# Every third low half of the weights is subtracted by GpSimd instead of VectorE

## The chip, the cores and the metric

The kernel runs on one core of one Trainium2 chip. The metric is the device time of one execution in microseconds (us); the median of three runs stands for a version. In the profile the engines are PE (TensorE, matmuls), PEld (its weight loads), DVE (VectorE), ACT (ScalarE), POOL (GpSimd) and SP (SyncE).

## The reference

A mixture of experts for 512 samples of 64 positions with 768 features. The input `x` is 100.7 MB; the weights of 4 gate heads, 8 experts and 4 output heads are 33 MB and are read twice.

```python
mask = x.sum(-1) != 0
scores = jnp.where(mask, jnp.einsum('bld,d->bl', x, aw), -jnp.inf)
p = jax.nn.softmax(scores, axis=-1)
feature = jnp.einsum('bl,bld->bd', p, x)
g_h = jax.nn.relu(jnp.einsum('bd,hdk->bhk', feature, gW1) + gb1)
g_all = jax.nn.softmax(jnp.einsum('bhk,hke->bhe', g_h, gW2) + gb2, axis=-1)
gate = g_all[jnp.arange(b), D]
h1 = relu((jnp.einsum('bd,edk->ebk', feature, eW1) + eb1[:, None]) * inv1[:, None] + bn1_b[:, None])
h2 = relu((jnp.einsum('ebk,eko->ebo', h1, eW2) + eb2[:, None]) * inv2[:, None] + bn2_b[:, None])
rep = jnp.einsum('be,ebo->bo', gate, h2)
out = (jnp.einsum('bo,hoc->bhc', rep, hW) + hb)[jnp.arange(b), D]
return jax.nn.softmax(out, axis=-1)
```

## The kernel before

The program is written by hand: each engine has its own instruction list in a fixed order, and semaphores tie the lists together. It has two kinds of work that run side by side.

The first is the reading of `x`, in 32 rounds of 3 MB. SP loads them into a ring of four rounds (`xring`). For each round VectorE multiplies eight tiles with `aw` and sums them (`prod_out`, line 680), ScalarE sums the plain rows for the mask (`copy_out`, line 457), a softmax follows, and TensorE adds the weighted rows to the features (line 1034). The first 16 rounds run alone; they give the features of the first 256 samples (chunk 0). The other 16 rounds run beside the second kind of work.

That second kind is the experts, for chunk 0 and then for chunk 1 of 256 samples. Each weight matrix is cut into units of 128 partitions x 1152 numbers (three blocks of 128 rows by 384 columns). There are 112 units in the order `g` (gate layer), then for each expert `a`, `b` (first layer) and `c` (second layer); the loop variable `s` or `u` counts them, and one pass of it is a slot. For 106 of them, the split units, the product is made of two halves of the weight: ScalarE rounds the unit to `whi` (`split_hi`, line 442), VectorE forms `wlo = wraw - whi` (`split_lo`, line 668), and TensorE computes hi x hi, hi x lo and lo x hi (lines 947 to 949, and 954 to 957 for the wide units of chunk 1, where two of these share a matmul). The other six are the second layers of the first three experts of chunk 0, which aren't split. ScalarE and VectorE split unit `s + 2` in slot `s`. `SPLITS[u]` is the running number of a split unit, 1 to 106.

GpSimd does almost nothing but issue the weight loads, in the order of the units. A raw unit lies in one of four buffers (`wraw`, `RAW = 4`), so the load of a split unit waits until the low half of the split unit four before it has been formed, for then the buffer has been read for the last time:

```python
pool.wait_ge(lo_ready, SPLITS[u] - RAW)
pool.dma_start(wraw[:, raw_slot(u), :, :], src).then_inc(w_loaded[raw_slot(u)], 16)
```

`whi` and `wlo` have three buffers each (`SPLIT = 3`): ScalarE rounds a unit into `whi` only after TensorE has done with the unit three before. VectorE's list in a slot holds besides the scoring of its share of a round the split of the expert's hidden layer (`h_hi`, `h_lo`, lines 758, 760, 736) and the sum over experts (lines 771, 775).

Of the kernel before, what the change touches and what calls it, by code (L numbers as in the profile page):

```python
# [5 lines left out]
F32 = mybir.dt.float32  # L6
# [3 lines left out]
ALU = mybir.AluOpType  # L10
# [12 lines left out]
RAW = 4  # L23
SPLIT = 3
AHEAD = 2
# [13 lines left out]
def rec_kernel(nc, x, D, aw, gW1, gb1, gW2, gb2, eW1, eb1, bn1_g, bn1_b, eW2, eb2, bn2_g, bn2_b, hW, hb, out):  # L39
# [16 lines left out]
    with ExitStack() as ctx:  # L56
        def sb(name, shape, dt=F32):
            return ctx.enter_context(nc.sbuf_tensor(name, shape, dt))
# [4 lines left out]
        def sem(name):  # L63
            return ctx.enter_context(nc.semaphore(name))
# [14 lines left out]
        SLOTS = len(UNITS)  # L79
        PANEL_AT = {p: n for n, p in enumerate(PANELS)}  # L80

        def is_native(c, q):
            return c == 0 and q < NATIVE
# [7 lines left out]
        def is_split(u):  # L91
            c, kind, q, _ = UNITS[u]
            return kind != "c" or not is_native(c, q)


        SPLITS = []
        for u in range(SLOTS):
            SPLITS.append((SPLITS[-1] if SPLITS else 0) + is_split(u))
        SPLIT_UNITS = [u for u in range(SLOTS) if is_split(u)]

        def raw_slot(u):
            return (SPLITS[u] - 1) % RAW

        def split_slot(u):
            return (SPLITS[u] - 1) % SPLIT
# [96 lines left out]
        wraw = sb("wraw", [P, RAW, KU, UNIT_COLS])  # L202
        whi = sb("whi", [P, SPLIT, KU, UNIT_COLS], F32R)
        wlo = sb("wlo", [P, SPLIT, KU, UNIT_COLS], F32R)
# [88 lines left out]

        hi_ready = sem("hi_ready")
        lo_ready = sem("lo_ready")
        half_used = sem("half_used")
        z_ready = sem("z_ready")
        z_read = sem("z_read")
# [27 lines left out]
        def x_count(r):  # L326
            return 16 * (r // RING_ROUNDS + 1)
# [30 lines left out]
        @block.sync  # L358
        def _(sp):
            def load_round(r):  # L360
                if r == FIRST_ROUNDS:

                    for u in range(AHEAD):
                        sp.wait_ge(w_loaded[u], 16)
                if r >= RING_ROUNDS:

                    sp.wait_ge(feat_added, r + 1 - RING_ROUNDS)
                for j in range(CG):
                    rr, jj = divmod(r * CG + j - IN_FLIGHT, CG)
                    if rr >= 0:  # L370
                        sp.wait_ge(x_loaded[rr % RING_ROUNDS][jj], x_count(rr))
                    b, rb = divmod(r, BLOCK_ROUNDS)
                    sp.dma_start(x_in[:, r % RING_ROUNDS, j, :, :],
                                 x_v[b, rb, :, j, :, :]).then_inc(x_loaded[r % RING_ROUNDS][j], 16)

            for r in range(ROUNDS):
                load_round(r)

            sp.wait_ge(out_ready, NCH)
            sp.dma_start(out.rearrange("(b p) c -> p b c", p=P), out_sb[:, :, :]).then_inc(stored, 16)  # L380
            sp.wait_ge(stored, 16)

        @block.gpsimd
        def _(pool):
            nc.gpsimd.memset(ident[:, :], 0.0).then_inc(ident_zero, 1)
            pool.wait_ge(ident_zero, 1)
            nc.gpsimd.affine_select(out=ident[:, :], in_=ident[:, :], compare_op=ALU.not_equal, fill=1.0,
                                    base=0, pattern=[[-1, P]], channel_multiplier=1).then_inc(ident_ready, 1)


            pool.wait_ge(zeroed, 1)
            pool.wait_ge(scored, 2)
            for a, at, src in ((0, 0, eb1), (0, N1, bn1_g), (0, 2 * N1, eb2), (1, 0, bn1_b), (1, N1, bn2_g),
                               (1, N1 + N2, bn2_b), (1, N1 + 2 * N2, gb1)):
                src = src.rearrange("e (m p) -> (e m) p", p=P)
                pool.dma_start(prm_rows[at:at + src.shape[0], a, :], src).then_inc(prm_loaded, 16)

            pool.dma_start(D_i.bitcast(I32), D.rearrange("(b p) -> b p", p=P)).then_inc(prm_loaded, 16)
            pool.dma_start(gW2_rows, gW2.rearrange("h (m p) e -> (h m) (p e)", p=P)).then_inc(prm_loaded, 16)
            pool.dma_start(hW_rows, hW.rearrange("h (m p) c -> (h m) (p c)", p=P)).then_inc(prm_loaded, 16)  # L400
            pool.dma_start(gb2_bc[:, :, :], gb2.partition_broadcast(P)).then_inc(prm_loaded, 16)
            pool.dma_start(hb_bc[:, :, :], hb.partition_broadcast(P)).then_inc(prm_loaded, 16)

            for u in range(SLOTS):
                c, kind, q, half = UNITS[u]
                if u in (0, 2):

                    r = FIRST_ROUNDS - 1
                    pool.wait_ge(x_loaded[r % RING_ROUNDS][CG - 2 if u == 0 else CG - 1], x_count(r))
                ks = slice(KU * half, KU * half + KU)  # L410
                if kind == "g":
                    src = gW1_v[q, :, ks, :]
                elif kind == "c":
                    src = eW2_v[q, :, ks, :]
                else:
                    cols = UNIT_COLS * (kind == "b")
                    src = eW1_v[q, :, ks, cols:cols + UNIT_COLS]
                if is_split(u):
                    if SPLITS[u] > RAW:

                        pool.wait_ge(lo_ready, SPLITS[u] - RAW)
                    pool.dma_start(wraw[:, raw_slot(u), :, :], src).then_inc(w_loaded[raw_slot(u)], 16)  # L422
                else:
                    if q == 0:

                        pool.wait_ge(logits_ready, 1)
                    else:
                        wait_unit_used(pool, unit_of(c, "c", q - 1, half))
                    pool.dma_start(w2raw[:, half, :, :], src).then_inc(w2_loaded[half], 16)

        @block.scalar
        def _(act):
            act.dma_start(aw_bc[:, :], aw.partition_broadcast(P)).then_inc(aw_loaded, 16)

            def split_hi(u):
# [3 lines left out]
                if SPLITS[u] > SPLIT:  # L439

                    wait_unit_used(act, SPLIT_UNITS[SPLITS[u] - 1 - SPLIT])
                nc.scalar.activation(whi[:, split_slot(u), :, :], wraw[:, raw_slot(u), :, :],  # L442
# [202 lines left out]
        def _(dve):  # L645
# [16 lines left out]
            dve.wait_ge(preset, 1)  # L662

            def split_lo(u):
                if u >= SLOTS or not is_split(u):
                    return
                dve.wait_ge(hi_ready, SPLITS[u])
                nc.vector.tensor_tensor(wlo[:, split_slot(u), :, :], wraw[:, raw_slot(u), :, :],  # L668
                                        whi[:, split_slot(u), :, :].bitcast(F32), ALU.subtract).then_inc(lo_ready, 1)
# [275 lines left out]
        def _(pe):  # L945
# [27 lines left out]
            def unit(u):  # L973
                c, kind, q, half = UNITS[u]
                panel = u // 2
                if is_split(u):
                    pe.wait_ge(lo_ready, SPLITS[u])
                    if kind == "c":
                        pe.wait_ge(h1_ready, h1_count(c, q, half))
                        a_hi, a_lo = h1_hi, h1_lo  # L980
                    else:
                        a_hi, a_lo = feat_hi[:, c, :, :], feat_lo[:, c, :, :]
                    slot = split_slot(u)
                else:
                    wait_loaded(pe, u)
                for m in range(MT):
                    bank = banks[:, bank_of(panel, m), :]
                    z = bank[:, 0:CHUNK]
                    cols = slice(P * m, P * m + P)
                    if half == 0:  # L990
                        wait_bank(panel, m)
                    for k in range(KU):
                        kk = KU * half + k
                        if is_wide(panel):
                            last = wide_products(bank, whi[:, slot, k, cols], wlo[:, slot, k, cols], feat[:, c, kk, :, :],
                                                 kk == 0, kk == KT - 1)
                        elif is_split(u):
                            last = products(z, whi[:, slot, k, cols], wlo[:, slot, k, cols], a_hi[:, kk, :],
                                            a_lo[:, kk, :], kk == 0, kk == KT - 1)
                        else:  # L1000
                            if m == 0:
                                pe.wait_ge(z_read, tiles(panel_of(c, "ab"[half], q), k))
                            last = nc.tensor.matmul(z, w2raw[:, half, k, cols], h1[:, kk, :], start=(kk == 0),  # L1003
                                                    stop=(kk == KT - 1))
                    if half == 1:
                        last.then_inc(z_ready, 1)
                if half == 0:
                    last.then_inc(half_used, 1)
# [194 lines left out]
```

## Time and profile before

| | |
|---|---|
| runs | 584.88 us median of 3 (584.25 to 585.24) |
| span of the profiled execution, first to last instruction | 581.4 us |
| the same against the median of the runs | 3.5 us less |
| TensorE busy | 515.3 us, 89% of the span |
| VectorE busy | 479.8 us, 83% |
| ScalarE busy | 460.1 us, 79% |
| GpSimd busy | 88.6 us, 15% |
| bytes read from HBM | 167 MB |

The profile is of one execution, and its span starts with the first instruction and ends with the last; what the runs' time has beyond it lies ahead of the first and behind the last one. Busy shares are means over stages with different limits: `x` alone up to about 145 us, both kinds of work together up to about 360 us, experts alone from there.

### The profile page before, as it was taken

The numbers are of one execution on the slowest core, as the hardware profiler recorded it, in microseconds if no ns is written. First come the engines' busy times: TensorE is split into PE (matmuls) and PEld (weight loads), VectorE is DVE, ScalarE is ACT, GpSimd is POOL, SyncE is SP. The second block draws the span as 40 slices with busy tenths as digits, with TensorE's granted clock in tenths as the row PEclk, the third lists the DMA queues.
The fourth block names the chain that finished last, engine by engine and source line by source line (L and its number), as shares of the span: only waits on it lengthen the run. The fifth ranks groups of instructions, "written<-read, shape, count | busy, mean of one in ns | idle before, by whom it ended". The sixth has DMA issues, their size and how long they took to land.

```text
span 581.4 us, 10779 instructions
## 1 busy us (share of the span) xinstructions
PE 515.3 (89%) x3974; PEld 407.1 (70%) x3974; DVE 479.8 (83%) x917; ACT 460.1 (79%) x959; POOL 88.6 (15%) x130
## 2 busy tenths in 40 slices
PE   0476556879999999999999999999999999999995
PEld 0111112335987888878888888889889998999894
DVE  6899998998998897979999999664477686768673
ACT  5899999897999788988999899655566666666662
POOL 3100000002113020211121211112212222222200
PEclk9967888589999999999999999999999999999999
DMA  8999999998999999999999974545546756575620
GB/s 313 377 400 403 402 399 402 401 394 331 407 389 398 385 391 393 390 393 391 362 340 369 377 268 123 173 144 164 166 139 187 208 167 195 166 211 165 193 82 0
DMA packets 52053, 168.02 MB, mean 289 GB/s; under 512 B 4629, under 2 KB 4757, under 8 KB 52001
## 3 DMA queue, kind: packets, MB, share of 16 engines
q1 hardware_dynamic: 35344, 100.68, 45.2%
q0 software_dynamic: 16512, 66.27, 34.7%
q8 instruction: 31, 0.51, 0.4%
q10 hardware_dynamic: 144, 0.39, 0.2%
q14 instruction: 22, 0.17, 0.1%
HBM read 167.32 MB, written 0.00 MB: 288 GB/s over the span
## 4 chain that ended last, share of the span: by engine, by line
PE 49%; DMA 30%; DVE 14%; issue 5%; ACT 2%; SPq 0%; POOL 0%; DVEq 0%; ACTq 0%
DMA xring<-in_r_x_dram 29%; PE banks L957 9%; PE banks L947 8%; PE banks L949 8%; PE banks L948 8%; DVE prod_out L680 6%; PE banks L956 5%; DVE wlo L668 4%; PE banks L1034 4%; PE banks L1003 3%; PE banks L954 2%; PE banks L955 1%; DMA wraw<-in_L_rec_gW_dram 1%; DVE h L771 1%; ACT copy_out L457 1%
## 5 line engine op out<-in xcount | busy, mean ns | idle before, releaser
L680 DVE CUSTOM_DVE_ANT_0 prod_out<-xring,aw_bc 128x768 bf16<-128x768 f32 x256 | 233.3, 948 | 8.6 <-DMA xring<-in_r_x_dram 7.0
L457 ACT ACTIVATE copy_out<-xring 128x768 bf16<-128x768 f32 x256 | 212.8, 833 | 11.4 <-DMA xring<-in_r_x_dram 10.4
L668 DVE TENSOR_TENSOR wlo<-wraw,whi 128x1152 fp32r<-128x1152 f32 x106 | 142.6, 1351 | 32.9 <-ACT whi L442 32.8
L442 ACT ACTIVATE whi<-wraw 128x1152 fp32r<-128x1152 f32 x106 | 122.8, 1159 | 49.6 <-PE banks L949 27.2
L947 PE MATMUL banks<-feat,whi 128*128 128x256 f32 x432 | 124.6, 288 | 1.9 <-ACT h L499 0.6
L949 PE MATMUL banks<-feat,wlo 128*128 128x256 f32 x432 | 122.2, 283 | 0.0
L948 PE MATMUL banks<-feat,whi 128*128 128x256 f32 x432 | 122.1, 283 | 0.0
L1034 PE MATMUL banks<-xring,pwin 128*32 128x384 f32 (+1 forms) x1024 | 112.6, 579 | 9.6 <-ACT pwin L475 9.6
L422 POOL DMA_DIRECT2D wraw<-in_L_rec_eW_dram x90 | 68.5, 761 | 246.0 <-DVE wlo L668 240.1
L957 PE MATMUL banks<-feat,whi 128*128 128x512 f32 x240 | 86.4, 396 | 0.0
L947 PEld LDWEIGHTS banks<-feat,whi 128*128 128x128 f32 x432 | 82.8, 192 | 2.9 <-ACT w2raw L501 1.0
L948 PEld LDWEIGHTS banks<-feat,whi 128*128 128x128 f32 x432 | 82.8, 192 | 0.0
L949 PEld LDWEIGHTS banks<-feat,wlo 128*128 128x128 f32 x432 | 82.7, 191 | 0.0
L1034 PEld LDWEIGHTS banks<-xring,pwin 128*32 128x32 f32 x1024 | 32.0, 124 | 60.2 <-issue 44.8
L947 PE MATMUL banks<-h_hi,whi 128*128 128x256 f32 x234 | 67.1, 287 | 2.3 <-DVE h_lo L736 1.5
L956 PE MATMUL banks<-feat,wlo 128*128 128x256 f32 x240 | 67.3, 280 | 0.0
L948 PE MATMUL banks<-h_lo,whi 128*128 128x256 f32 x234 | 66.2, 283 | 0.0
L949 PE MATMUL banks<-h_hi,wlo 128*128 128x256 f32 x234 | 66.1, 283 | 0.0
L499 ACT ACTIVATE h<-banks,bias,scale 128x256 f32<-128x256 f32 x96 | 51.6, 557 | 16.6 <-PE banks L949 15.4
L957 PEld LDWEIGHTS banks<-feat,whi 128*128 128x128 f32 x240 | 45.2, 188 | 8.5
L457 ACT ACTIVATION_READ_ACCUMULATOR copy_out<-xring 128x1 f32 x256 | 48.1, 188 | 0.0
L947 PEld LDWEIGHTS banks<-h_hi,whi 128*128 128x128 f32 x234 | 44.8, 191 | 3.5 <-issue 2.3
(118 smaller groups left out, 565.6 us busy)
## 6 DMA issues: line engine op xcount, KB each, us to landing
xring<-in_r_x_dram SPq DMA_DIRECT2D x128, 768.0 KB, 8.5
wraw<-in_L_rec_eW_dram POOLq DMA_DIRECT2D x90, 576.0 KB, 5.1
wraw<-in_L_rec_gW_dram POOLq DMA_DIRECT2D x16, 576.0 KB, 4.8
w2raw<-in_L_rec_eW_dram POOLq DMA_DIRECT2D x6, 576.0 KB, 8.4
aw_bc<-in_L_rec_aw_dram ACTq DMA_DIRECT2D x1, 384.0 KB, 5.4
w2raw<-in_L_rec_gW_dram POOLq DMA_DIRECT2D x1, 48.0 KB, 5.5
h<-in_L_rec_eb_dram POOLq DMA_DIRECT2D x1, 24.0 KB, 5.3
h<-in_L_rec_bn_g_dram POOLq DMA_DIRECT2D x1, 24.0 KB, 5.1
```

What stands on the lines that cost most here:

```text
L422: pool.dma_start(wraw[:, raw_slot(u), :, :], src).then_inc(w_loaded[raw_slot(u)], 16)
L442: nc.scalar.activation(whi[:, split_slot(u), :, :], wraw[:, raw_slot(u), :, :], ACT.Copy).then_inc(hi_ready, 1)
L457: nc.scalar.activation(copy_out[:, t % 2, :], x_in[:, r % RING_ROUNDS, j, i, :], ACT.Copy, accum_out=rowsum[:, r % 2, t:t + 1]).then_inc(s ...
L499: ins = nc.scalar.activation(dest, src, ACT.Relu, bias=bias[:, col:col + 1], scale=scale[:, col:col + 1])
L668: nc.vector.tensor_tensor(wlo[:, split_slot(u), :, :], wraw[:, raw_slot(u), :, :], whi[:, split_slot(u), :, :].bitcast(F32), ALU.subtract) ...
L680: nc.vector.tensor_tensor_reduce(out=prod_out[:, t % 2, :], in0=x_in[:, r % RING_ROUNDS, j, i, :], in1=aw_bc[:, :], scale=1.0, scalar=0.0, ...
L947: nc.tensor.matmul(psum_tile, w_hi, a_hi, start=first, stop=False)
L948: nc.tensor.matmul(psum_tile, w_hi, a_lo, start=False, stop=False)
L949: return nc.tensor.matmul(psum_tile, w_lo, a_hi, start=False, stop=last)
L956: nc.tensor.matmul(bank[:, 0:CHUNK], w_lo, a[:, 0, :], start=False, stop=False)
L957: return nc.tensor.matmul(bank, w_hi, both, start=False, stop=last)
L1034: last = nc.tensor.matmul(feat_ps[32 * j:32 * j + 32, half, 0:DM // 2 + half], pwin[:, 2 * j + i, at:at + 32], xring[:, r % RING_ROUNDS, j, i,
```

## The change

A split unit whose running number is a multiple of three (and that isn't among the first four units) gets its low half from GpSimd; VectorE leaves it out. The operation, its operands and its buffers are the same. These are the numbers 6, 9, ..., 105, 34 of the 106. GpSimd does the subtraction of unit `u` in its own list right behind the issue of the load of unit `u + 2`. A second semaphore, `pool_lo_ready`, counts GpSimd's low halves, and whoever needs a low half waits for both counts (`wait_lo`).

```diff
+        def is_pool(u):
+
+            return is_split(u) and u >= RAW and SPLITS[u] % 3 == 0
...
+        def wait_lo(eng, u):
+
+            if POOL_SPLITS[u]:
+                eng.wait_ge(pool_lo_ready, POOL_SPLITS[u])
+            eng.wait_ge(lo_ready, SPLITS[u] - POOL_SPLITS[u])
...
+            def split_lo(u):
+                if u < 0 or not is_pool(u):
+                    return
+                pool.wait_ge(hi_ready, SPLITS[u])
+                nc.gpsimd.tensor_tensor(wlo[:, split_slot(u), :, :], wraw[:, raw_slot(u), :, :],
+                                        whi[:, split_slot(u), :, :].bitcast(F32), ALU.subtract).then_inc(pool_lo_ready, 1)
+
             for u in range(SLOTS):
...
-                        pool.wait_ge(lo_ready, SPLITS[u] - RAW)
+                        wait_lo(pool, SPLIT_UNITS[SPLITS[u] - 1 - RAW])
...
+                split_lo(u - AHEAD)
...
-                if u >= SLOTS or not is_split(u):
+                if u >= SLOTS or not is_split(u) or is_pool(u):
                     return
                 dve.wait_ge(hi_ready, SPLITS[u])
...
-                    pe.wait_ge(lo_ready, SPLITS[u])
+                    wait_lo(pe, u)
```

GpSimd's list from the third native second layer (`w2raw`) to the end of the program, before: `wraw` is the raw unit that a load fills, and the loads stand there one behind the other, the last 48 of expert weights alone, each waiting for a low half of VectorE.

```order
L429 DMA w2raw<-in_L_rec_eW_dram 128x3x384 [waits half_used]
L429 DMA w2raw<-in_L_rec_eW_dram 128x3x384 [waits z_ready]
L422 DMA wraw<-in_L_rec_eW_dram 128x3x384 [waits lo_ready] x4
L429 DMA w2raw<-in_L_rec_eW_dram 128x3x384 [waits half_used]
L429 DMA w2raw<-in_L_rec_eW_dram 128x3x384 [waits z_ready]
L422 DMA wraw<-in_L_rec_eW_dram 128x3x384 [waits lo_ready] x30
L422 DMA wraw<-in_L_rec_gW_dram 128x1152 [waits lo_ready] x8
L422 DMA wraw<-in_L_rec_eW_dram 128x3x384 [waits lo_ready] x48
L56 UNCONDITIONAL_BRANCH
```

The same end of GpSimd's list in the change:

```order
L444 DMA wraw<-in_L_rec_eW_dram 128x3x384 [waits lo_ready,pool_lo_ready] x3
L423 TENSOR_TENSOR wlo<-wraw,whi 128x1152 [waits hi_ready]
L444 DMA wraw<-in_L_rec_eW_dram 128x3x384 [waits lo_ready,pool_lo_ready] x3
L423 TENSOR_TENSOR wlo<-wraw,whi 128x1152 [waits hi_ready]
L444 DMA wraw<-in_L_rec_eW_dram 128x3x384 [waits lo_ready,pool_lo_ready] x2
L423 TENSOR_TENSOR wlo<-wraw,whi 128x1152 [waits hi_ready]
L56 UNCONDITIONAL_BRANCH
```

A subtraction, which waits for ScalarE's high half, now stands between every three loads, and the loads behind it can't be issued before it.

VectorE's list near the last rounds of `x`, before: `prod_out` and `score` are the scoring of a tile, `h` and `rep` the sum over experts, `wlo` a low half (that of split unit 45 here).

```order
L771 TENSOR_TENSOR h<-h,turn_ps 128x768 [waits z_read,rep_added,gate_bc_ready]
L775 TENSOR_TENSOR rep<-rep,h 128x768 [waits gated_ready]
L680 ISA prod_out,score<-xring,aw_bc 128x768 [waits scored]
L680 ISA score 128x1
L695 TENSOR_REDUCE neg_max<-banks 8x2 [waits scores_turned]
L668 TENSOR_TENSOR wlo<-wraw,whi 128x1152 [waits hi_ready]
L680 ISA prod_out,score<-xring,aw_bc 128x768 [waits scored,x_loaded3_2]
```

The same place of VectorE's list in the change:

```order
L796 TENSOR_TENSOR h<-h,turn_ps 128x768 [waits z_read,rep_added,gate_bc_ready]
L800 TENSOR_TENSOR rep<-rep,h 128x768 [waits gated_ready]
L705 ISA prod_out,score<-xring,aw_bc 128x768 [waits scored]
L705 ISA score 128x1
L720 TENSOR_REDUCE neg_max<-banks 8x2 [waits scores_turned]
L705 ISA prod_out,score<-xring,aw_bc 128x768 [waits scored,x_loaded3_2]
```

The subtraction is gone from it, and the scoring goes straight on; nothing else on VectorE changes its place.

## Rows read from the trace of the kernel before

**Rows 1.** Busy time in three stretches (start:end us, length, each engine, clock, DMA).

```profile
175.00:266.00 91.00, 90.21 (x728) 73.79 (x726) 76.10 (x160) 79.50 (x181) 15.95 (x21) 1.00 1.03 392
266.00:359.00 93.00, 92.28 (x828) 78.39 (x827) 92.38 (x166) 87.63 (x187) 15.97 (x21) 1.00 0.90 329
375.00:560.00 185.00, 185.00 (x1313) 169.68 (x1312) 126.14 (x160) 116.91 (x167) 39.73 (x54) 1.00 0.58 174
```

**Rows 2.** Waits of TensorE, 145 to 575 us (total, times, longest).

```profile
PE banks L947 <- DVE h_lo L736: 1.5, 1, 1.5
PE banks L947 <- ACT h L499: 1.2, 2, 0.7
PE banks L947 <- ACT h L501: 0.5, 1, 0.5
PE banks L947 <- ACT w2raw L501: 0.5, 1, 0.5
PE turn_ps L1059 <- DVE gateT L845: 0.3, 1, 0.3
PE banks L947 <- DVE feat L712: 0.2, 1, 0.2
```

**Rows 3.** The chain that ended last, between 355 and 366 us.

```profile
358.16 0.95 DVE prod_out L680
...
359.12 0.20 DVE neg_max L695
...
359.56 0.29 ACT prob L464
...
363.39 0.46 ACT h L499
...
363.89 0.39 PE banks L947
```

**Rows 4.** VectorE's costliest groups between 266 and 359 us (busy, mean ns).

```profile
L680 DVE CUSTOM_DVE_ANT_0 prod_out<-xring,aw_bc 128x768 bf16<-128x768 f32 x51 | 46.6, 949 | 0.0
L668 DVE TENSOR_TENSOR wlo<-wraw,whi 128x1152 fp32r<-128x1152 f32 x21 | 28.3, 1348 | 0.9 <-ACT whi L442 0.9
L758 DVE CAST h_hi<-h 128x768 fp32r<-128x768 f32 x7 | 3.8, 549 | 0.0
```

**Rows 5.** Timeline: low halves 24 and 45, and TensorE's starts on them.

```profile
265.32 1.36 DVE L668 TENSOR_TENSOR wlo<-wraw,whi 128x1152 fp32r<-128x1152 f32 x1 [0.86 <-ACT whi L442]
...
274.08 0.37 PE L947 MATMUL banks<-feat,whi 128*128 128x256 f32 x1
...
359.24 1.34 DVE L668 TENSOR_TENSOR wlo<-wraw,whi 128x1152 fp32r<-128x1152 f32 x1
...
361.92 0.36 PE L947 MATMUL banks<-h_hi,whi 128*128 128x256 f32 x1
```

**Rows 6.** GpSimd's groups by shape (busy, mean ns, idle before).

```profile
L422 POOL DMA_DIRECT2D wraw<-in_L_rec_eW_dram x90 | 68.5, 761 | 246.0 <-DVE wlo L668 240.1 <-issue 6.0
...
L387 POOL TENSOR_SCALAR_AFFINE_SELECT ident<-ident 128x128 f32<-128x128 f32 x1 | 0.3, 284 | 0.2 <-POOL ident L385 0.2
L385 POOL MEMSET ident<- 128x128 f32 x1 | 0.2, 205 | 0.3 <-POOLq L1191 0.3
```

**Rows 7.** Weight loads: issue to landing, 266:359 us first, then 440:560 us.

```profile
DMA to landing us min/median/max: 4.3/7.4/8.3
...
DMA to landing us min/median/max: 4.2/4.4/6.5
```

**Rows 8.** Timeline, 454 to 475 us: loads 75, 78, 81, and their splits.

```profile
454.84 0.76 POOL L422 DMA_DIRECT2D wraw<-in_L_rec_eW_dram  x1 [3.54 <-DVE wlo L668]
...
463.14 0.76 POOL L422 DMA_DIRECT2D wraw<-in_L_rec_eW_dram  x1 [1.51 <-DVE wlo L668]
...
463.92 1.16 ACT L442 ACTIVATE whi<-wraw 128x1152 fp32r<-128x1152 f32 x1
...
466.82 2.62 DVE L668 TENSOR_TENSOR wlo<-wraw,whi 128x1152 fp32r<-128x1152 f32 x2
...
469.65 0.39 PE L954 MATMUL banks<-feat,whi 128*128 128x512 f32 x1
...
473.07 1.17 ACT L442 ACTIVATE whi<-wraw 128x1152 fp32r<-128x1152 f32 x1 [1.60 <-PE banks L957]
474.04 0.76 POOL L422 DMA_DIRECT2D wraw<-in_L_rec_eW_dram  x1 [3.54 <-DVE wlo L668]
```

More of the change, by code:

```diff
@@ L99, in rec_kernel @@
         SPLIT_UNITS = [u for u in range(SLOTS) if is_split(u)]
+        def is_pool(u):
+            return is_split(u) and u >= RAW and SPLITS[u] % 3 == 0
+        POOL_SPLITS = []
+        for u in range(SLOTS):
+            POOL_SPLITS.append((POOL_SPLITS[-1] if POOL_SPLITS else 0) + is_pool(u))
+        def wait_lo(eng, u):
+            if POOL_SPLITS[u]:
+                eng.wait_ge(pool_lo_ready, POOL_SPLITS[u])
+            eng.wait_ge(lo_ready, SPLITS[u] - POOL_SPLITS[u])
         def raw_slot(u):
@@ L295, in rec_kernel @@
         lo_ready = sem("lo_ready")
+        pool_lo_ready = sem("pool_lo_ready")
         half_used = sem("half_used")
@@ L429, in _ @@
                     pool.dma_start(w2raw[:, half, :, :], src).then_inc(w2_loaded[half], 16)
+                split_lo(u - AHEAD)
+            for u in range(SLOTS - AHEAD, SLOTS):
+                split_lo(u)
         @block.scalar
```

## The prediction

> **What bounds the kernel now.** I read three views in this order. First the busy time by stretches [rows 1]. From 175 us on TensorE is busy without a break: 90.2 of 91 us, 92.3 of 93, 185 of 185. Since the ends of matmuls are modelled, a busy TensorE alone proves little, so the second view is its waits [rows 2]: between 145 and 575 us they come to 1.5 + 1.2 + 0.5 + 0.5 + 0.3 + 0.2 = 4.2 us in all, the longest 1.5 us. From about 145 us on this kernel runs at the pace of TensorE's own instructions. The third is the chain that ended last, and here one must be careful. Just ahead of 363.9 us it passes through VectorE's scoring, a maximum, ScalarE's exponential and a bank read before it reaches TensorE [rows 3], and VectorE is busy 92.38 of the 93 us from 266 to 359 [rows 1]. One is tempted to read that VectorE bounds this stretch and that every microsecond taken from it is won. But TensorE loses well under a microsecond at each such place. VectorE is full there, and TensorE is full too: the two are matched. So work taken off VectorE can give back at most the few tenths for which TensorE waits, while work added to it has nowhere to go.
>
> How matched they are shows in the lead of the low halves. Low half 24 is ready at 265.32 + 1.36 = 266.68 us and TensorE begins on that unit at 274.08: a lead of 7.4 us. Low half 45 is ready at 360.58 and used at 361.92: 1.34 us [rows 5]. In 93 us VectorE falls back by 6 us against TensorE, and just doesn't stop it. Before 266 it idles 91 - 76.1 = 14.9 us and from 375 to 560 it idles 58.9 us [rows 1].
>
> **What is taken away.** Between 266 and 359 us VectorE forms 21 low halves at 1348 ns [rows 4]; a third, 7, go. That is 7 x 1.35 = 9.45 us of VectorE's time. They are the numbers 27 to 45. The other 27 of the 34 (6 to 24 before, 48 to 105 behind) lie where it idles anyway and are worth nothing by themselves.
>
> **What is added.** GpSimd gets 34 subtractions of 128x1152 with two inputs. The trace before has no such instruction on GpSimd, so I bound it by the two nearest rows [rows 6]. The memset of 128x128 takes 205 ns for 128 numbers in each partition; scaled to 1152 this is 205 x 9 = 1.85 us, with no input read at all: the lower end. The affine select reads one input and takes 284 ns: 284 x 9 = 2.56 us. If each of two inputs cost as much again, it would be 5.1 us: the upper end. I take 2.56 us, since the affine select is the nearer kind of work (it reads, computes and writes), and since its 284 ns hold a fixed part that scaling by nine counts nine times, which makes room for the second input. GpSimd has the time: 34 x 2.56 = 87 us beside 88.6 us busy of 581.
>
> The Trainium skill (GPSIMD Engine Reference, section 3.1) gives 4497 ns on GpSimd against 2293 ns on VectorE for an addition of 2048 fp32 numbers; scaled to 1152 that is an estimate of 2.5 us, which would leave the sum below as it is.
>
> **Does VectorE go on while GpSimd subtracts?** This decides the sign, and no row shows it: in the trace before GpSimd computes only in the first 1.5 us. The bounds: VectorE loses nothing, or it stands for the whole 2.56 us. In between, with a held share h, each moved low half changes VectorE's time by 2.56 h - 1.35, so the change is a loss as soon as h exceeds 0.53. What the rows do show is that VectorE's instructions there nearly all read two inputs from the memory they would share with GpSimd: scoring 46.6 and low halves 28.3 of 92 us, and that a subtraction reads its two inputs at 1348 / 1152 = 1.17 ns a pair, 0.59 ns for a number, while the cast with one input needs 549 / 768 = 0.71 ns for a number [rows 4]. VectorE thus already takes in numbers at its highest rate when it reads two inputs, and a neighbour that wants streams of its own could well take them from it. I take the held end, h = 1, as the likelier, and keep both.
>
> The Trainium skill (SBUF — State Buffer, section "Who interferes with whom") speaks plainly against the change: a VectorE instruction with two inputs in SBUF reads the second through an interface that it shares with GpSimd, and against a GpSimd instruction that reads SBUF, whichever starts second is blocked until the first is done. By that rule h is 1 here; by GpSimd's quiet trace it could be anything, and no run here shows it yet.
>
> **The sum, held.** VectorE loses 1.35 and stands 2.56 us for each of 7 low halves: 7 x 1.21 = +8.5 us between 266 and 359. Of that 0.6 us fit in its idle time and 1.3 us are what is left of the lead at low half 45. The other 6.5 us come out as waits of TensorE, which has no slack after it, as the later slots follow one another without a gap. Ahead of 266 us the 7 moved low halves add 8.5 us to VectorE, where it idles 14.9: I take nothing, at the most 3 us if they fall badly. After 375 us 1.21 us more in each third unit fit into its idle 58.9 us: nothing. So the span becomes 581.4 + 6.5 = 587.9, and against the median of the runs, 3.5 us above the span, 584.9 + 6.5 = **591.4 us**.
>
> **GpSimd's queue.** Each subtraction stands ahead of three loads, and it can start only when ScalarE has rounded its unit. At 454 to 475 us [rows 8]: high half 75 is done at 465.08, the subtraction would end at 467.7, and behind it comes load 78, which was issued at 463.14 and now goes at 467.7. With the usual 4.4 us to landing [rows 7] it arrives at 472.1, and ScalarE wants it at 473.07: 1.0 us to spare. Low half 75 itself would be ready at 467.7, TensorE wants it at 469.65. As a loop, subtraction to subtraction: 0.1 for the wait, 4.4 landing, 1.17 rounding, 0.1, 2.56, together 8.3 us, against (474.04 - 454.84) / 2 = 9.6 us for three units. It fits; it stops fitting when the subtraction takes 3.8 us. While `x` still loads, landing takes 7.4 us: 11.3 us against the 13.3 us that three of 21 units take in 93 us. So this queue costs nothing at 2.56 us, but its reserve is small.
>
> **The rivals.**
> - *VectorE isn't held.* For it: all instructions of GpSimd before ran without any visible cost. Then VectorE gains 9.45 us of idle time between 266 and 359, and TensorE gets back what it waits for on that side: the place at 363.9, of the two waits for that bank read that make 1.2 us the longer with 0.7 us [rows 2], at the most 2 us with what ScalarE gains in its turn. 584.9 - 0.7 = 584.2 us, from 582.9 to 585.3 with a late load here or there. Mostly no measurable change, in the better part of it faster. This is the case on the other side; it decides as soon as h is below 0.53.
> - *Held about half*, h from 0.3 to 0.8: 7 x (2.56 h - 1.35) is -4 to +4.9 us for VectorE, of which TensorE gets -1 to +3: 584 to 588 us.
> - *GpSimd is slow and its queue becomes the bound.* At 5.1 us the loop takes 10.9 us against 9.6 after 375 us, where the numbers 48 to 105 make 20 turns: +26 us; while `x` loads 13.9 against 13.3, 7 turns: +4. About 615 us. Against it: it needs twice the affine select's rate for the second input.
>
> **How the numbers follow.** Held 0.54, not held 0.28, half 0.10, slow queue 0.08. The held case by itself goes from 586 (subtraction of 1.85 us: 7 x 0.5 = 3.5, less 1.9) to 597 (3.4 us: 7 x 2.05 = 14.4, less 1.9). About 0.2% of the time, 1.2 us, is what a measurement here can tell from no change. Faster by more than that: 0.12 of the not held case, 0.02 of the half, 0.01 of the rest, together 0.15. Within it: 0.13 + 0.05 + 0.02 = 0.20. Slower: 0.65. The range from 583 to 598 takes in the held case with both of its ends and most of the other two, and leaves out the slow queue (0.08) and the best of the not held case (0.1).
>
> **What would show it.** Right: VectorE's `prod_out` and `wlo` last longer than 949 and 1348 ns on the mean between 266 and 360 us, by the time that a subtraction on GpSimd overlaps them; GpSimd's subtraction takes about 2.6 us; TensorE's waits in that stretch grow to 6 or 7 us, released by VectorE or by ScalarE behind it; after 375 us TensorE still has none. Wrong: VectorE's means stay and it shows some 9 us of idle time there (not held); or GpSimd's subtractions last 4 us and more and ScalarE's `whi` waits for landings of `wraw` (slow queue).

## The result and the profile after

The change makes the kernel slower: 596.34 us median (592.92 to 597.45, 4 runs) against 584.81 us (584.25 to 585.24, 4 runs), a ratio of 1.0182 with the interval [1.0161, 1.0204]. The medians differ by 11.5 us, the ratio says 10.6 us (9.4 to 11.9). The prediction had +6.5 us. The profiled execution of the change has a span of 594.7 us and ran 596.48 us.

The busy time of the same three stretches as in [rows 1] (start:end in us, length, then each engine's busy time):

```profile
175.00:266.00 91.00, 90.71 (x741) 73.46 (x734) 80.03 (x155) 80.39 (x184) 27.74 (x26) 1.00 1.03 391
266.00:359.00 93.00, 87.95 (x775) 75.16 (x774) 91.84 (x149) 82.36 (x174) 38.84 (x27) 1.00 0.87 319
...
375.00:560.00 185.00, 185.00 (x1323) 168.05 (x1323) 125.41 (x141) 115.21 (x167) 87.84 (x73) 0.99 0.52 170
```

From 266 to 359 us VectorE is still full, though every third subtraction has left it, and it does fewer instructions (149 after 166); TensorE has lost 4.3 us of its 92.28. From 375 us on TensorE is as full as before, but its granted clock has a mean of 0.99 there and not 1.00, which comes back below. The waits of TensorE from 145 us to the end (total, times, longest) say what it lost them to:

```profile
PE banks L972 <- ACT h L524: 7.5, 5, 2.5
PE banks L972 <- DVE h_lo L761: 2.0, 1, 2.0
PE banks L972 <- ACT h L526: 1.7, 1, 1.7
PE banks L1059 <- ACT pwin L500: 1.5, 1, 1.5
```

The first row answers to the 1.2 us of [rows 2], and all five waits lie between 266 and 375 us: +6.3 us. The next view, ScalarE's waits from 266 to 375 us, shows what stands behind that bank read; in the kernel before the same stretch has 3.4 us of it in three waits, the longest 2.0, so it has grown by 6.1 us:

```profile
ACT prob L489 <- DVE neg_max L720: 9.5, 5, 3.1
```

So the delay runs from VectorE's scoring over its maximum to ScalarE's exponential, and from there to the bank read (`h`, line 524) queued behind it. The chain that ended last shows one such place, start and length in us:

```profile
365.75 0.04 DVE rep L800
365.79 2.34 issue
368.13 0.94 DVE prod_out L705
...
369.09 0.21 DVE neg_max L720
...
369.53 0.29 ACT prob L489
...
373.36 0.46 ACT h L524
```

It is the path of [rows 3], with 2.34 us of "issue" behind the start of `rep`: time in which VectorE waited for nothing that the profile shows. VectorE's groups from 266 to 359 us (busy us, mean ns) tell where such time lies:

```profile
L705 DVE CUSTOM_DVE_ANT_0 prod_out<-xring,aw_bc 128x768 bf16<-128x768 f32 x47 | 47.5, 1050 | 0.0
L693 DVE TENSOR_TENSOR wlo<-wraw,whi 128x1152 fp32r<-128x1152 f32 x13 | 17.5, 1350 | 0.0
L800 DVE TENSOR_TENSOR rep<-rep,h 128x768 f32<-128x768 f32 x3 | 8.4, 2784 | 0.1
...
L711 DVE TENSOR_SCALAR penalty<-rowsum 128x8 f32<-128x8 f32 x6 | 5.9, 990 | 0.0
```

Against [rows 4] `prod_out` has gone from 949 to 1050 ns on the mean, and `wlo` hasn't moved. `rep` took 958 ns before and `penalty`, an instruction on eight numbers, 163 ns. A mean hides that few instructions carry the whole of it. GpSimd's timeline (start us, length us) has eight subtractions between 266 and 375 us:

```profile
267.75 3.38 POOL L423 TENSOR_TENSOR wlo<-wraw,whi 128x1152 fp32r<-128x1152 f32 x1 [5.70 <-ACT whi L467]
283.17 3.18 POOL L423 TENSOR_TENSOR wlo<-wraw,whi 128x1152 fp32r<-128x1152 f32 x1 [6.09 <-ACT whi L467]
295.05 2.67 POOL L423 TENSOR_TENSOR wlo<-wraw,whi 128x1152 fp32r<-128x1152 f32 x1 [1.59 <-ACT whi L467]
...
324.06 5.69 POOL L423 TENSOR_TENSOR wlo<-wraw,whi 128x1152 fp32r<-128x1152 f32 x1 [4.01 <-ACT whi L467]
336.06 2.67 POOL L423 TENSOR_TENSOR wlo<-wraw,whi 128x1152 fp32r<-128x1152 f32 x1 [1.33 <-ACT whi L467]
```

VectorE's timeline has one long instruction for each of the eight. Those that belong to the rows above, and the last `prod_out` ahead of the one at 327.14:

```profile
269.49 2.46 DVE L800 TENSOR_TENSOR rep<-rep,h 128x768 f32<-128x768 f32 x1
283.72 2.65 DVE L711 TENSOR_SCALAR penalty<-rowsum 128x8 f32<-128x8 f32 x1
295.07 3.47 DVE L705 CUSTOM_DVE_ANT_0 prod_out<-xring,aw_bc 128x768 bf16<-128x768 f32 x1
...
326.26 0.94 DVE L705 CUSTOM_DVE_ANT_0 prod_out<-xring,aw_bc 128x768 bf16<-128x768 f32 x1
327.14 2.64 DVE L711 TENSOR_SCALAR penalty<-rowsum 128x8 f32<-128x8 f32 x1
336.64 2.90 DVE L800 TENSOR_TENSOR rep<-rep,h 128x768 f32<-128x768 f32 x1
```

The `prod_out` that begins 0.02 us behind the subtraction at 295.05 lasts 3.47 us, 2.52 more than its neighbours: VectorE stands until GpSimd is done. The other way round, the subtraction at 324.06 takes 5.69 us, and the last 2.64 of them coincide with the long `penalty`; in the three microseconds ahead of that VectorE does one `prod_out` behind the other at 0.94 us each, and there GpSimd is the one that stands. The longer lengths of the eight on VectorE (the others are a `rep` of 2.99 at 310.08, a `prod_out` of 3.24 at 352.05 and a `rep` of 2.46 at 365.75) add up to 1.50 + 2.49 + 2.52 + 2.03 + 2.48 + 1.94 + 2.29 + 1.50 = 16.75 us.

On GpSimd itself the page has 34 subtractions (count, busy us, mean ns):

```profile
L423 POOL TENSOR_TENSOR wlo<-wraw,whi 128x1152 fp32r<-128x1152 f32 x34 | 97.7, 2872 | 144.9 <-ACT whi L467 144.9
```

An undisturbed one takes 2.66 to 2.68 us; the mean is larger because of those that had to wait for VectorE.

The waits of TensorE are not all that this stretch loses. ScalarE's rounding of one and the same split unit, number 25 and then number 49 (start us, length us; the kernel before first, then the change), shows by how much the work is late:

```profile
270.89 1.16 ACT L442 ACTIVATE whi<-wraw 128x1152 fp32r<-128x1152 f32 x1
372.56 1.16 ACT L442 ACTIVATE whi<-wraw 128x1152 fp32r<-128x1152 f32 x1 [0.57 <-PE banks L949]
...
273.20 1.16 ACT L467 ACTIVATE whi<-wraw 128x1152 fp32r<-128x1152 f32 x1
383.99 1.16 ACT L467 ACTIVATE whi<-wraw 128x1152 fp32r<-128x1152 f32 x1 [0.57 <-PE banks L974]
```

The change is 2.3 us late at unit 25 and 11.4 us late at unit 49, so it loses 9.1 us in between, 2.8 more than the waits grew by. Most of that is TensorE's clock. Behind the last of the five waits (2.46 us, until 373.86) the granted clock falls to half, 1.2 GHz instead of 2.4, for 3.4 us, and matmuls of one kind start 0.21 us apart instead of 0.12:

```profile
374.60:377.90 3.30, 3.30 (x18) 2.81 (x21) 2.44 (x6) 1.70 (x5) 0.76 (x1) 0.50 0.27 80
```

Half of 3.4 us is 1.7 us of matmul time. Behind a wait as long at 345.19 (2.47 us) the clock stays at 1.00, so the length of the wait alone doesn't decide it. In the kernel before it is 1.00 in all of this stretch. From unit 49 to the last one, 106, the change stays 11.4 us late.

### The profile page after: what moved, and what is told of

Read it like the earlier page. It is cut to its first block, busy times and chain, and to the rows that moved or that the text cites. A ratio compares the mean times of both kernels' runs of the same rounds, so it can differ in the third digit from the quotient of the medians.

```text
span 594.7 us, 10927 instructions
## 1 busy us (share of the span) xinstructions
PE 519.1 (87%) x3974; PEld 409.8 (69%) x3974; DVE 492.4 (83%) x883; ACT 459.6 (77%) x959; POOL 185.4 (31%) x164
## 4 chain that ended last, share of the span: by engine, by line
PE 50%; DVE 13%; issue 6%; ACT 2%; DMA 1%; ACTq 0%; POOL 0%; DVEq 0%
PE banks L982 9%; PE banks L972 8%; PE banks L974 8%; PE banks L973 8%; DVE prod_out L705 6%; PE banks L1059 5%; PE banks L981 4%; PE banks L1028 3%; DVE wlo L693 3%; PE banks L979 2%; DMA wraw<-in_L_rec_eW_dram 1%; DVE penalty L711 1%; ACT copy_out L482 1%; PE banks L980 1%; DVE h_hi L783 1%
## 5 line engine op out<-in xcount | busy, mean ns | idle before, releaser
L705 DVE CUSTOM_DVE_ANT_0 prod_out<-xring,aw_bc 128x768 bf16<-128x768 f32 x256 | 248.1, 1007 | 9.3 <-DMA xring<-in_r_x_dram 7.8
L482 ACT ACTIVATE copy_out<-xring 128x768 bf16<-128x768 f32 x256 | 212.7, 833 | 12.3 <-DMA xring<-in_r_x_dram 11.4
L423 POOL TENSOR_TENSOR wlo<-wraw,whi 128x1152 fp32r<-128x1152 f32 x34 | 97.7, 2872 | 144.9 <-ACT whi L467 144.9
L693 DVE TENSOR_TENSOR wlo<-wraw,whi 128x1152 fp32r<-128x1152 f32 x72 | 98.6, 1372 | 32.6 <-ACT whi L467 32.5
L1059 PE MATMUL banks<-xring,pwin 128*32 128x384 f32 (+1 forms) x1024 | 112.5, 579 | 10.6 <-ACT pwin L500 10.6
L972 PEld LDWEIGHTS banks<-feat,whi 128*128 128x128 f32 x432 | 82.8, 192 | 5.9 <-ACT h L524 3.1
L973 PEld LDWEIGHTS banks<-feat,whi 128*128 128x128 f32 x432 | 82.8, 192 | 0.0
L972 PE MATMUL banks<-h_hi,whi 128*128 128x256 f32 x234 | 68.4, 292 | 6.9 <-ACT h L524 4.9
L973 PE MATMUL banks<-h_lo,whi 128*128 128x256 f32 x234 | 67.5, 288 | 0.0
L974 PE MATMUL banks<-h_hi,wlo 128*128 128x256 f32 x234 | 67.5, 288 | 0.0
L761 DVE SCALAR_TENSOR_TENSOR h_lo<-h,h_hi 128x768 fp32r<-128x768 f32 x16 | 40.2, 2510 | 29.7 <-ACT h_hi L557 24.4
L444 POOL DMA_DIRECT2D wraw<-in_L_rec_gW_dram x16 | 8.6, 540 | 141.5 <-DMA xring<-in_r_x_dram 117.2
```

The source lines that it names most:

```text
L423: nc.gpsimd.tensor_tensor(wlo[:, split_slot(u), :, :], wraw[:, raw_slot(u), :, :], whi[:, split_slot(u), :, :].bitcast(F32), ALU.subtract) ...
L482: nc.scalar.activation(copy_out[:, t % 2, :], x_in[:, r % RING_ROUNDS, j, i, :], ACT.Copy, accum_out=rowsum[:, r % 2, t:t + 1]).then_inc(s ...
L705: nc.vector.tensor_tensor_reduce(out=prod_out[:, t % 2, :], in0=x_in[:, r % RING_ROUNDS, j, i, :], in1=aw_bc[:, :], scale=1.0, scalar=0.0, ...
L972: nc.tensor.matmul(psum_tile, w_hi, a_hi, start=first, stop=False)
L973: nc.tensor.matmul(psum_tile, w_hi, a_lo, start=False, stop=False)
L974: return nc.tensor.matmul(psum_tile, w_lo, a_hi, start=False, stop=last)
```

## The experiments

The theory is that VectorE stands while GpSimd subtracts. The rivals are that GpSimd's queue delays the weight loads behind a subtraction, and that the loss comes from some place that the prediction took for free. All kernels are edits of the change. The first four share one chip and 15 runs of the kernel before (583.81 us), the last four another and 35 runs (583.82 us).

**GpSimd as busy, without reading.** Three memsets of the same buffer, one behind the other, take the place of each subtraction. The low halves of 34 units are zero.

```diff
-                nc.gpsimd.tensor_tensor(wlo[...], wraw[...], whi[...], ALU.subtract).then_inc(pool_lo_ready, 1)
+                for n in range(3):
+                    ins = nc.gpsimd.memset(wlo[:, split_slot(u), :, :].bitcast(F32), 0.0)
+                    if n < 2:
+                        links[0] += 1
+                        ins.then_inc(link_pool, 1)
+                        pool.wait_ge(link_pool, links[0])
+                ins.then_inc(pool_lo_ready, 1)
```

> Three fills of the same wlo with zeros take the place of GpSimd's subtraction, each waiting for the one before: by the memset rows some 1.1 us each, together 3.3 us and more, so GpSimd is busy no shorter than in the change, its list has the same order, and the low halves come no earlier; but it reads nothing from memory. (The low halves of these 34 units are zero, so the output is another one.) Held theory (VectorE stands while GpSimd reads): nothing stands any more, VectorE keeps its 9.45 us between 266 and 359 us, 583 to 586 us. Queue theory (loads and low halves late behind GpSimd's arithmetic): as slow as the change or slower, 596 to 600 us.

585.65 us, ratio 1.0029 [1.0016, 1.0043]. The memsets from the page, and VectorE's groups from 266 to 359 us:

```profile
L426 POOL MEMSET wlo<- 128x1152 f32 x102 | 108.7, 1066 | 169.7 <-ACT whi L474 165.8
```

```profile
L712 DVE CUSTOM_DVE_ANT_0 prod_out<-xring,aw_bc 128x768 bf16<-128x768 f32 x52 | 47.3, 950 | 0.0
L700 DVE TENSOR_TENSOR wlo<-wraw,whi 128x1152 fp32r<-128x1152 f32 x14 | 18.9, 1352 | 1.9 <-ACT whi L474 1.9
...
L790 DVE CAST h_hi<-h 128x768 fp32r<-128x768 f32 x7 | 5.9, 838 | 0.0
...
L718 DVE TENSOR_SCALAR penalty<-rowsum 128x8 f32<-128x8 f32 x7 | 2.7, 379 | 0.0
```

GpSimd is busy 11 us longer than in the change, its queue is the same, and five sixths of the loss are gone. VectorE's instructions with two inputs have their old lengths. So the loss is not GpSimd's time in its queue; it needs the subtraction's reads. What grows are two instructions with one input, the cast from 549 to 838 ns and `penalty` from 163 to 379 ns.

**The subtraction one load later.** It stands behind the load of unit `u + 3`.

```diff
-                split_lo(u - AHEAD)
-            for u in range(SLOTS - AHEAD, SLOTS):
+                split_lo(u - AHEAD - 1)
+            for u in range(SLOTS - AHEAD - 1, SLOTS):
```

> GpSimd's subtraction of unit u stands behind the load of unit u + 3 instead of u + 2, so that only loads that need this very low half stand behind it. Held theory: the same number of subtractions holds VectorE as long, 594 to 598 us. Queue theory: the load that was needlessly late is on time again, 585 to 589 us.

594.48 us, ratio 1.0182 [1.0167, 1.0197]: no smaller than the change's. In its trace ScalarE's rounding of the units 25 and 49 lies 9.4 us further apart than in the kernel before (9.1 in the change). The queue as the main cause falls a second time.

**Only the units 27 to 45, and only those from 48 on.** The others stay on VectorE.

```diff
-            return is_split(u) and u >= RAW and SPLITS[u] % 3 == 0
+            return is_split(u) and u >= RAW and SPLITS[u] % 3 == 0 and 27 <= SPLITS[u] <= 45
```

> GpSimd takes only the seven low halves 27, 30, ... 45, where VectorE is full. Held theory: the 7 us of this stretch alone, 591 to 593 us. Queue theory: the queue is short by a fraction of a microsecond here and the loads land before they are wanted, so little: 585 to 588 us.

```diff
-            return is_split(u) and u >= RAW and SPLITS[u] % 3 == 0
+            return is_split(u) and u >= RAW and SPLITS[u] % 3 == 0 and SPLITS[u] >= 48
```

> GpSimd takes only the twenty low halves 48, 51, ... 105, where VectorE idles a third of the time. Held theory: VectorE stands as often, but in its idle time: 584 to 586 us. Queue theory: here a load has only 1.0 us to spare, which the measured 2.7 us and what precedes them use up in twenty turns: 588 to 592 us.

The seven units make 592.31 us, ratio 1.0145 [1.0125, 1.0166], +8.5 us (7.3 to 9.7). The first row of TensorE's waits has the very numbers of the whole change:

```profile
PE banks L972 <- ACT h L524: 7.5, 5, 2.5
```

The fallen clock is there as well: 0.50 from 372.9 to 376.3 us, behind the last of these waits. By ScalarE's rounding of the units 25 and 49 this kernel too loses 9.1 us in between.

The twenty units from 48 on make 585.45 us, ratio 1.0028 [1.0016, 1.0039], +1.6 us, although VectorE is held there each time. Its group from 440 to 560 us, 958 ns in the kernel before:

```profile
L761 DVE SCALAR_TENSOR_TENSOR h_lo<-h,h_hi 128x768 fp32r<-128x768 f32 x12 | 32.6, 2715 | 23.5 <-ACT h_hi L557 18.3 <-PE banks L982 5.3
```

Twelve times 1.76 us, and TensorE is busy all of the 185 us from 375 to 560: the same hold is free where VectorE has idle time. What is seen of the 1.6 us is 0.5 at the end: the `h_lo` before the last is held (2.71 us from 562.54 on), so the last one is late, and TensorE waits 2.0 us for it after 1.5 [rows 2]. The rest isn't located.

**A read of one input.** GpSimd copies `wraw` to `wlo`, so that the low halves of 34 units are the raw units.

```diff
-                nc.gpsimd.tensor_tensor(wlo[...], wraw[...], whi[...], ALU.subtract).then_inc(pool_lo_ready, 1)
+                nc.gpsimd.tensor_copy(wlo[:, split_slot(u), :, :], wraw[:, raw_slot(u), :, :]).then_inc(pool_lo_ready, 1)
```

> GpSimd copies wraw to wlo instead of subtracting: one input read from memory instead of two, all else as in the change. (The low half of these 34 units is the raw weight, so the output is another one.) If VectorE stands for as long as GpSimd reads, whatever number of inputs it reads, the two-input instructions of VectorE that meet a copy are stretched by its duration: the copy should take some 1.1 to 1.8 us (between the memset of 1.07 us that was measured and the affine select's rate), the moved low half costs -1.35 + 1.1 to 1.8 each, about nothing, and the time is that of the run without reads, 584 to 587 us, with prod_out above 950 ns on the mean. If only a second input of GpSimd collides, the same time, but with prod_out at 949 ns as before.

583.08 us, ratio 0.9975 [0.9961, 0.999]. The copies from the page, then VectorE's groups from 266 to 359 us:

```profile
L423 POOL CAST wlo<-wraw 128x1152 fp32r<-128x1152 f32 x34 | 52.2, 1536 | 164.1 <-ACT whi L466 164.1
```

```profile
L704 DVE CUSTOM_DVE_ANT_0 prod_out<-xring,aw_bc 128x768 bf16<-128x768 f32 x52 | 50.1, 1003 | 0.0
...
L784 DVE TENSOR_TENSOR h_lo<-h,h_hi 128x768 fp32r<-128x768 f32 x7 | 8.4, 1195 | 0.2
```

A read of one input holds VectorE too: `prod_out` 1003 after 949 ns, `h_lo` 1195 after 958. But an undisturbed copy takes 1.14 us, less than the 1.35 us that VectorE saves, and VectorE's idle time in this stretch grows from 0.6 to 2.8 us: the sign turns. It is the prediction's formula, 2.56 h - 1.35, with 1.14 in the place of 2.56.

**The relief without its price.** One load later, and GpSimd writes one number in each partition only. The low halves of 34 units are left as they were.

```diff
-                nc.gpsimd.tensor_tensor(wlo[...], wraw[...], whi[...], ALU.subtract).then_inc(pool_lo_ready, 1)
+                nc.gpsimd.memset(wlo[:, split_slot(u), 0, 0:1].bitcast(F32), 0.0).then_inc(pool_lo_ready, 1)
```

> Every third low half is left out by VectorE, and GpSimd writes one number per partition in its place (0.1 us), one load later than in the change, so that nothing is held and no load waits. (The low halves of these 34 units are left as they are, so the output is another one.) It is the most that any relief of VectorE by these units can bring. If TensorE and VectorE are matched between 266 and 359 us: 582.5 to 584.5 us against some 584 before, within 0.2% or little more. If VectorE bounds that stretch, as the chain of the kernel before suggests: 9.45 us less, capped by ScalarE's 87.6 busy us of 93, so 577 to 580 us.

582.84 us, ratio 0.9978 [0.9964, 0.9993], 1.3 us less. The stretch from 266 to 359 us:

```profile
266.00:359.00 93.00, 92.37 (x829) 78.47 (x828) 85.23 (x162) 88.15 (x189) 17.31 (x30) 1.00 0.91 332
```

VectorE has 7.8 us of idle time now, TensorE is as full as in [rows 1], and 1.3 us (0.4 to 2.1) is all that comes of it.

**Only the units 6 to 24, and the same one load later.** They tell whether the early part's loss is the hold or the queue.

```diff
-            return is_split(u) and u >= RAW and SPLITS[u] % 3 == 0
+            return is_split(u) and u >= RAW and SPLITS[u] % 3 == 0 and SPLITS[u] <= 24
```

> GpSimd takes only the seven low halves 6 to 24, in the order of the change. What the sums of the other two parts leave of the change is about 1.5 us. Hold: it comes from VectorE standing while it is nearly full between 145 and 175 us, and stays in the next run too. Queue: it comes from load 9, issued 6 us late behind subtraction 6, for which ScalarE waits 1.8 us: here 585.5 to 586.5 us.

> The same seven low halves, each one load later in GpSimd's list, so that load 9 isn't behind subtraction 6. Hold: as the run before, 585.5 to 586.5 us. Queue: 583.5 to 584.5 us, like the kernel before.

The first is 585.52 us, ratio 1.0031 [1.0014, 1.0047], +1.8 us; the second 584.48 us, ratio 1.0009 [0.9993, 1.0024], no difference shown. ScalarE's waits from 145 to 180 us in the first:

```profile
ACT whi L467 <- DMA wraw<-in_L_rec_eW_dram: 2.0, 1, 2.0
```

The same in the change is 1.8 us, and there GpSimd's timeline has its reason:

```profile
161.72 2.78 POOL L423 TENSOR_TENSOR wlo<-wraw,whi 128x1152 fp32r<-128x1152 f32 x1 [4.88 <-ACT whi L467]
164.45 1.56 POOL L444 DMA_DIRECT2D wraw<-in_L_rec_eW_dram  x2
```

Load 9, issued at 158.33 us in the kernel before, stands behind the subtraction of unit 6, which waits for ScalarE, and goes at 164.45. ScalarE waits 1.8 us for it to land and rounds the unit at 171.81, and TensorE waits 1.5 us for `pwin` behind it (fourth row of its waits above). One load later the order is turned:

```profile
161.10 0.78 POOL L444 DMA_DIRECT2D wraw<-in_L_rec_eW_dram  x1 [3.08 <-DVE wlo L693]
163.22 2.75 POOL L423 TENSOR_TENSOR wlo<-wraw,whi 128x1152 fp32r<-128x1152 f32 x1 [1.34 <-ACT whi L467]
```

and neither the wait for the landing nor the one for `pwin` is there. The memset kernel, which keeps the queue but not the hold, has both again (2.4 and 2.1 us) and a loss of 0.29%. The two intervals overlap, so that the queue is the cause here rests on the traces more than on the times. From ScalarE's rounding of split unit 7 to that of unit 10 it takes 12.2 us in the kernel before, 13.9 in the change, 14.1 with the units 6 to 24 alone and 14.5 with the memsets, but 12.0 in both kernels whose subtractions stand one load later.

The three parts alone come to 1.45 + 0.31 + 0.28 = 2.04%, a little more than the whole's 1.82%.

## Why the prediction was right or wrong

**TensorE and VectorE are matched.** Right. 7.8 us of free idle time on VectorE are worth 1.3 us; the prediction allowed at most 2.

**VectorE is held for the whole subtraction.** Right in kind: one VectorE instruction for each of the eight subtractions, and no loss of that size once GpSimd doesn't read. The Trainium skill (SBUF — State Buffer, section "Who interferes with whom") has it that whichever of the two starts second is blocked until the first is done; the trace agrees in both directions, with 3.47 us for a `prod_out` of 0.95 and 5.69 for a subtraction of 2.67. In size h is a little under 1: the seven held instructions of 27 to 45 are 16.75 - 1.50 = 15.25 us longer, 2.18 each, which is 0.82 of 2.67.

**The subtraction takes 2.56 us.** Nearly: 2.66 to 2.68 undisturbed. The scaled affine select was a good neighbour, the bounds of 1.85 and 5.1 far too wide. The estimate of 2.5 us from the Trainium skill (GPSIMD Engine Reference, section 3.1) was nearly as near.

**8.5 us held, less 0.6 idle and less 1.3 of lead, is 6.5, all of it as waits of TensorE.** TensorE's waits grew by 6.3 us, but that this is so near is luck, as two errors cancel in it. VectorE lost 15.25 - 9.45 = 5.8 us and not 8.5; and the 1.9 us of cover weren't there. The lead was read at the low halves, and TensorE doesn't wait for these: it waits for ScalarE's bank read behind the scoring, the path of [rows 3], on which the prediction itself had seen TensorE wait already. That path had no reserve to lose. And the waits were not the whole price: the stretch lost 9.1 us, of which 1.7 are the fallen clock behind the last wait, a term that the sum doesn't have.

**In which instructions it would show.** Half right. `prod_out` is longer on the mean, `wlo` isn't at all (1350 ns). The held ones are two `prod_out`, four `rep` and two `penalty`; the last has one input only, and the prediction had looked at instructions with two. That GpSimd gets in where a run of two-input instructions ends is read from places such as the `penalty` at 327.14 and wasn't tested.

**Before 266 us nothing.** Mis-sized: +1.8 us, inside the 3 us that were allowed if it fell badly, but by another mechanism. The prediction looked for VectorE's idle time there, which does take in the hold; the cost came from GpSimd's queue.

**GpSimd's queue costs nothing.** This step failed. It was worked out as a loop in the two steady stretches, and holds there. It wasn't worked out at its start: load 9, behind the first subtraction on GpSimd, which waits for a high half, was issued 6.1 us later (the load ahead of it only 1.3 us), and 1.5 us of TensorE went at the end of it.

**After 375 us nothing.** Right from 378 to 560 us, in spite of `h_lo` at 2.7 times its length (2598 after 958 ns from 440 to 560). Missed: the end of the program, where nothing hides the hold of the `h_lo` before the last (0.5 us).

**What stays open.** The units 27 to 45 alone cost 8.5 us (7.3 to 9.7) by the runs and 9.1 by the trace, of which TensorE's waits are 6.3 and the fallen clock 1.7. The 1.1 that are left no view places, nor 1.1 of the last part's 1.6. In the profiled execution of the change the clock also falls behind the wait for the last `h_lo`: it is 0.50 from 583 to 586 us, and the matmuls from the wait to the output heads take 4.8 us after 3.3 in the kernel before. In the trace of the units from 48 on it stays at 1.00 behind the same wait, so this differs between the two traces, and no run shows how often it happens. A wait on a bank read near 153 us is 0.5 us in the trace of before and 0.3 to 3.4 in the others, also in those where GpSimd hasn't computed yet by then; it differs from one profiled execution to the next, so nothing is put down to it. The spans differ by 13.3 us, more than the runs do. In the trace this is 2.3 us up to unit 25, 9.1 to unit 49 and 1.9 at the end. Every run that lists both has a time 1.7 to 1.9 us above its span, so the 3.5 us of the kernel before mean that its profiled execution was shorter than its median run, at about 583.2 us.

## What to carry to other kernels

Ahead of taking work off a full engine, read how long the engine behind it really waits: here a full VectorE was worth 1.3 us. In this kernel each subtraction that moved from VectorE to GpSimd cost VectorE 0.8 of GpSimd's own time for it, less the 1.35 us that it saved, where VectorE was busy, and little where it idled (+1.6 us for twenty units). Only the copy of 1.14 us, which holds VectorE for less than it saves, made the kernel faster. Where GpSimd also issues loads, look at the first load behind the moved work, not only at the steady loop. And when waits of TensorE don't add up to what the runs lost, read the granted clock behind them.

## What the runs showed of the hardware that was not expected

GpSimd can be kept out as well: a run of `prod_out` at 0.94 us each left a subtraction of 2.67 us waiting for 3 us, and the wait is counted as its own busy time. The hold is never shown as a wait on either engine, only as a longer instruction. A memset on GpSimd, which only writes, leaves VectorE's two-input instructions alone (950 and 1352 ns) but lengthens its cast (838 after 549 ns) and the one-input `penalty` (379 after 163 ns). TensorE's granted clock was 0.50 for 3.4 us behind one wait of 2.46 us and 1.00 behind another of 2.47, in the same execution.
